# Self-attention's value product in column tiles, with the probabilities divided by GpSimd ahead of their transposes

### Which function is being tuned?

```python
def sdpa(q, k, v):                       # per head: q, k, v are 100 x 8
    scores = jnp.einsum('bid,bjd->bij', q, k) * SCALE
    probs = jax.nn.softmax(scores, axis=2)
    return jnp.einsum('bij,bjd->bid', probs, v)
...
def attention(x, ctx, Wq, Wkv, Wo, bo):
    q = x @ Wq
    k, v = jnp.split(ctx @ Wkv, 2, axis=-1)
    out = lowmem_attention(heads_to_batch(q), heads_to_batch(k), heads_to_batch(v))
    return batch_to_heads(out) @ Wo + bo
...
x = attention(ln32(x, ln1_s, ln1_b), ln32(x, ln1_s, ln1_b), Wq1, Wkv1, Wo1, bo1) + x
```

### Which lines change?

The sixteen value products of self-attention take the values as weights and the transposed probabilities as what streams, and write the result transposed, four heads side by side in the columns' quadrants. ScalarE copies the four quadrants to `pv`. The output projection is four accumulating products over `pv`, with `wo1` laid out to match (zero rows where `pv` holds nothing of this product). The transpose `osT` and its copy are gone. The row sums are taken group by group, and GpSimd multiplies each group of four heads by the reciprocals before it is transposed; the multiply of VectorE behind the product is gone. `y` becomes an alias of `x6`. Nearly all of `PLACES` is new, for all streams and passes.

```diff
-        ("probTs", 4, "act", "cross1"), ("os", 1, "dve", "cross1"), ("osT", 1, "act", "cross1"), ("outs", 1, "dve", "cross1")],
+        ("probTs", 4, "act", "cross1"), ("os", 1, "act", "cross1"), ("outs", 1, "dve", "cross1")],
...
-        wo1 = sb("wo1", [P, D])
+        wo1 = sb("wo1", [P, 4, D])
...
-        y = sb("y", [T, D])
+        y = x6
...
                         for g in range(4):
                             yield 77.5 + 1.5 * g
-                            pe.wait_ge(*nth("exps", g + 1))
+                            pe.wait_ge(*nth("probs", g + 1))
...
                         for h in range(H):
-                            last = mm(bank("os")[0:T, h * DH:(h + 1) * DH], probT[0:T, h, :], vs[:, h * DH:(h + 1) * DH], start=True, stop=True)
+                            g, j = h // 4, h % 4
+                            last = mm(bank("os")[32 * j:32 * j + DH, g * T:(g + 1) * T], vs[:, h * DH:(h + 1) * DH], probT[0:T, h, :],
+                                      start=True, stop=True)
                         last.then_inc(sem("os"), 1)
-                        yield 86
-                        transpose("osT", on["cross1"][:], D, T, *nth("os_out", 1))
                         yield 88
-                        project("outs", oT["cross1"][:], wo1[:], T, D, *nth("osT_out", 1))
+                        pe.wait_ge(*nth("os_out", 1))
+                        bank_free(pe, "outs")
+                        for g in range(4):
+                            last = mm(bank("outs")[0:T, 0:D], pv[:, g * T:(g + 1) * T], wo1[:, g, :], start=(g == 0), stop=(g == 3))
+                        last.then_inc(sem("outs"), 1)
...
                         yield 87
-                        move("osT", 0, oT["cross1"][:], bank("osT")[:, 0:T])
+                        act.wait_ge(*nth("os", 1))
+                        for j in range(4):
+                            q = slice(32 * j, 32 * j + DH)
+                            last = nc.scalar.activation(pv[q, :], bank("os")[q, 0:4 * T], ACT.Copy)
+                        last.then_inc(sem("os_out"), 1)
...
+                        def own_sums(g):
+                            dve.wait_ge(*nth("exps", g + 1))
+                            r = stat["cross1"][0:T, 32 + 4 * g:36 + 4 * g]
+                            link(v.tensor_reduce(r, sm[:, 4 * g:4 * g + 4, 0:T], AX.X, ALU.add))
+                            v.reciprocal(r, r).then_inc(sem("rsums"), 1)
+
...
+                            if g:
+                                yield 72.3 + 1.8 * g
+                                own_sums(g - 1)
                         yield 78.5
-                        sums("cross1", T, "s")
-                        yield 85
-                        dve.wait_ge(*nth("rsums", 1))
-                        dve.wait_ge(*nth("os", 1))
-                        v.tensor_tensor(on["cross1"][:].rearrange("p (h d) -> p h d", d=DH), bank("os")[0:T, 0:D].rearrange("p (h d) -> p h d", d=DH),
-                                        wide(stat["cross1"][0:T, 32:48], DH), ALU.mult).then_inc(sem("os_out"), 1)
+                        own_sums(3)
...
+                        for g in range(4):
+                            yield 73 + 1.8 * g
+                            pool_eng.wait_ge(*nth("rsums", g + 1))
+                            d = sm[:, 4 * g:4 * g + 4, 0:T]
+                            g_ = stat["cross1"][0:T, 32 + 4 * g:36 + 4 * g]
+                            nc.gpsimd.tensor_tensor(d, d, g_.unsqueeze(2).to_broadcast([T, 4, T]), ALU.mult).then_inc(sem("probs"), 1)
...
+def _by_quadrant(w):
+
+    out = np.zeros((4, P // 4, 4, D), w.dtype)
+    out[:, :DH] = w.reshape(4, 4, DH, D).transpose(1, 2, 0, 3)
+    return out.reshape(P, 4, D)
```

More of the change, by code:

```diff
@@ L236 @@
                 [0.2, 12, 50, 58],
-                [1.2, 3.762, 49.618, 57.418]),
+                [1.2, 3.762, 45.214, 53.014]),
             "cross1": (
@@ L242 @@
                 [19.85, 32, 44.15, 56.3],
-                [37.561, 56.818, 73.826, 82.197]),
+                [52.414, 62.222, 77.724, 83.532]),
             "stacks1": (
                 [77.7, 89.1, 100.5, 111.9],
-                [63.026, 66.626, 70.226, 74.426]),
+                [58.622, 62.822, 68.814, 72.414]),
             "keys2": (
                 [105],
-                [78.026]),
+                [66.422]),
         },
@@ L292 @@
                  45.35, 50, 66, 69, 72, 73.8, 75.6, 77.4, 78.2, 79.7, 81.2, 82.7, 87],
[5 rows of a table removed]
[5 rows of a table added]
             "prep1": (
                 [0.6, 46, 48, 50, 53, 55, 57],
[1 row of a table removed]
[1 row of a table added]
             "local": (
                 [2, 29, 31, 34.5, 36.5, 38.5, 40.5, 41, 43, 45, 47, 49, 51, 68],
-                [6.857, 33.491, 36.205, 40.597, 42.825, 46.027, 47.561, 50.099, 52.165, 53.471, 54.741, 56.845,
-                 58.406, 80.935]),
+                [6.857, 31.825, 33.791, 38.095, 40.699, 44.387, 44.947, 45.507, 46.777, 48.218, 49.661, 52.166,
+                 54.767, 80.669]),
             "keys2": (
                 [98.7, 100.7, 102.7],
-                [26.573, 30.376, 66.022]),
+                [55.881, 58.663, 62.716]),
         },
@@ L334 @@
                 [3, 5.5, 8, 14, 16, 18, 20, 22, 24, 26, 28, 33.8, 35.8, 37.2, 37.8, 39.2, 39.8, 41.2, 42.5, 60],
-                [3.299, 8.626, 10.31, 17.858, 19.266, 20.674, 22.174, 26.483, 27.89, 29.298, 31.309, 39.474, 41.702,
-                 43.086, 44.372, 45.405, 46.438, 47.54, 49.074, 62.195]),
[2 rows of a table added]
             "prep1": (
                 [13, 47, 49, 51],
-                [4.599, 12.052, 14.957, 23.582]),
[1 row of a table added]
             "cross1": (
-                [58, 61],
-                [56.434, 58.659]),
[2 rows of a table added]
             "keys2": (
                 [99.5, 101.5, 103.5],
-                [63.026, 65.931, 68.833]),
[1 row of a table added]
         },
@@ L351 @@
                 [0.2, 12, 50, 58],
-                [0, 23.83, 45.341, 52.541]),
+                [0, 18.994, 45.416, 52.616]),
             "local": (
@@ L360 @@
                 [7, 12.5, 24, 30, 35.5, 47],
-                [7.594, 14.794, 19.03, 22.63, 29.727, 41.741]),
+                [7.594, 15.394, 21.394, 24.994, 30.236, 54.416]),
             "cross1": (
                 [14],
-                [18.394]),
+                [14.794]),
             "maxima2": (
                 [22.55, 36.5, 50.45, 64.4],
-                [23.23, 28.777, 39.134, 65.931]),
+                [20.794, 27.394, 36.468, 44.216]),
             "stacks1": (
                 [77.7, 89.1, 100.5, 111.9],
-                [58.317, 69.391, 85.268, 97.39]),
+                [59.93, 72.814, 84.511, 97.143]),
             "maxima1": (
                 [19.85, 32, 44.15, 56.3],
-                [67.179, 81.115, 91.543, 100.99]),
+                [68.281, 80.364, 95.604, 100.743]),
             "keys2": (
                 [105],
-                [76.971]),
+                [91.459]),
         },
@@ L531 @@
         "sync": {
+            "prep1": (
+                [0.2, 12, 50, 58],
+                [0, 16.337, 55.066, 62.266]),
+            "local": (
+                [0],
+                [0.6]),
             "final": (
                 [0.3, 37],
-                [0, 73.352]),
-            "prep1": (
-                [0.2, 12, 50, 58],
-                [1.8, 24.414, 51.945, 59.145]),
-            "local": (
-                [0],
-                [2.4]),
+                [1.8, 72.301]),
             "queries2": (
                 [5],
-                [4.673]),
+                [5.249]),
             "stacks2": (
                 [7, 12.5, 24, 30, 35.5, 47],
-                [8.561, 16.361, 20.214, 43.434, 44.034, 48.345]),
+                [9.137, 18.137, 21.737, 47.266, 47.866, 51.466]),
             "cross1": (
                 [14],
-                [15.761]),
+                [25.337]),
             "maxima2": (
                 [22.55, 36.5, 50.45, 64.4],
-                [23.814, 32.951, 42.053, 93.101]),
+                [25.937, 32.814, 42.36, 64.066]),
             "stacks1": (
                 [77.7, 89.1, 100.5, 111.9],
-                [67.897, 79.704, 94.301, 106.957]),
+                [68.523, 83.855, 95.308, 105.377]),
             "maxima1": (
                 [19.85, 32, 44.15, 56.3],
-                [74.376, 88.588, 102.667, 112.1]),
+                [76.742, 88.126, 102.281, 109.246]),
             "keys2": (
                 [105],
-                [98.523]),
+                [98.908]),
         },
@@ L567 @@
                  30.9, 31.85, 32.8, 33.75, 34.7, 35.65, 36.6, 37.55, 38.5, 39.45, 40.4, 41.35, 42.3, 43.25, 44.2,
[7 rows of a table removed]
[7 rows of a table added]
             "prep1": (
                 [8, 9, 45, 47, 49, 52, 54, 56],
[1 row of a table removed]
[4 rows of a table added]
+            "final": (
+                [0.4, 0.8, 1.2, 3.5, 6, 8, 16, 18, 20, 21.3, 22.6, 29, 30.3, 31.6, 33.5],
```

(170 more changed lines are left out.)

### What did one profiled run look like?

How to read it: one execution, slowest core, us unless ns; L and a number is a source line. 1 busy time by engine, 2 the same in 40 slices (tenths; PEclk the granted TensorE clock), 3 DMA queues, 4 the chain that set the end, 5 groups by cost and what they waited for, 6 DMA issues and landing times. The chain is left out here.

```text
span 3954.6 us, 117477 instructions
## 1 busy us (share of the span) xinstructions
PE 3635.4 (92%) x45824; PEld 2648.3 (67%) x45824; DVE 3031.7 (77%) x7110; ACT 2330.0 (59%) x5089; POOL 1310.0 (33%) x1898
## 2 busy tenths in 40 slices
PE   4789999999999999999999999999999999999987
PEld 3566776767676666676666777666767666667654
DVE  2678788777888777788787878777778877787753
ACT  0356666666666656666666656566666666666663
POOL 2433333333333333334333334333333333333210
PEclk9999999999999999999999999999999999999997
DMA  2343333443333343433433433343333344343332
GB/s 71 76 99 106 99 88 97 114 103 99 103 84 102 109 114 88 111 86 100 107 108 98 110 98 88 98 113 101 101 100 87 98 114 114 88 115 88 97 84 48
DMA packets 229109, 385.96 MB, mean 98 GB/s; under 512 B 120310, under 2 KB 129384, under 8 KB 228444
## 3 DMA queue, kind: packets, MB, share of 16 engines
q1 hardware_dynamic: 228700, 379.48, 36.3%
HBM read 301.58 MB, written 77.53 MB: 96 GB/s over the span
## 5 line engine op out<-in xcount | busy, mean ns | idle before, releaser
L1928 ACT ACTIVATE prob<-unit 128x400 f32<-128x400 f32 x3072 | 1429.2, 502 | 697.6 <-PE unit L1612 573.4
L2117 DVE TENSOR_REDUCE mx<-rowmax 128x1 f32<-128x481 f32 (+3 forms) x2496 | 1545.8, 648 | 148.2 <-PE rowmax L1581 140.1
L1612 PE MATMUL unit<-q_stack,k_stack 128*128 128x200 bf16 x6144 | 933.9, 255 | 106.9 <-PEq L2451 75.1
L1581 PE MATMUL rowmax<-khi,q_rows 128*128 128x481 bf16 (+3 forms) x2496 | 841.8, 374 | 86.2 <-DVE mx L2117 54.1
L1612 PEld LDWEIGHTS unit<-q_stack,k_stack 128*128 128x128 bf16 x6144 | 539.0, 100 | 454.0 <-issue 191.1
L1627 PE MATMUL pv_acc<-prob,v_aug 128*9 128x100 f32 x24576 | 683.7, 255 | 6.2 <-issue 4.2
L1627 PEld LDWEIGHTS pv_acc<-prob,v_aug 128*9 128x9 f32 x24576 | 508.3, 92 | 208.9 <-issue 125.0
L1581 PEld LDWEIGHTS rowmax<-khi,q_rows 128*128 128x128 bf16 (+1 forms) x2496 | 240.1, 101 | 290.3 <-DVE mx L2117 147.2
L2370 POOL TENSOR_TENSOR kf<-kf,khi 128x481 f32<-128x481 f32 (+1 forms) x192 | 211.8, 1103 | 376.5 <-ACT kf L1896 373.4
L2374 POOL TENSOR_TENSOR klo<-kf,kmid 128x481 bf16<-128x481 f32 (+1 forms) x192 | 211.7, 1103 | 15.4
L2398 POOL TENSOR_TENSOR kbd<-rope_a,rope_b 64x101 f32<-64x101 f32 x512 | 203.0, 396 | 40.1
(11 more groups left out here) (198 smaller groups left out, 6011.6 us busy)
## 6 DMA issues: line engine op xcount, KB each, us to landing
k_stack<-k_parts SPq DMA_DIRECT2D x1536, 90.2 KB, 3.3
ctxT<-in_ctxT SPq DMA_DIRECT2D x160, 722.0 KB, 5.4
k_parts<-khi SPq DMA_DIRECT2D x64, 361.0 KB, 2.6
k_parts<-kmid SPq DMA_DIRECT2D x64, 361.0 KB, 3.3
k_parts<-klo SPq DMA_DIRECT2D x64, 361.0 KB, 3.6
ctxN<-in_ctx_main SPq DMA_DIRECT2D x32, 704.0 KB
q_stack<-q_parts SPq DMA_DIRECT2D x768, 12.5 KB
q_stack<-mrow SPq DMA_DIRECT2D x128, 0.8 KB
```

The lines of the kernel that those rows point to most:

```text
L1581: mm(rowmax[0:w, n % 2, 0:cw], flat[:, t * P:t * P + w], kpart[L, "hi"][:, at:at + cw], start=True, stop=True).then_inc(sem(f"max{L}_score ...
L1612: last = mm(unit[:, u % 2, i * 2 * T:(i + 1) * 2 * T], k_stack[:, p, at:at + P], qs[:, 2 * p * T:2 * (p + 1) * T], start=True, stop=True)
L1928: nc.scalar.activation(prob[u % PROBS][:], unit[:, u % 2, 0:GROUP * T], ACT.Exp, scale=scale).then_inc(sem(f"prob{L}"), 1)
L2117: v.tensor_reduce(mx[L][0:w, t, s:s + 1], rowmax[0:w, n % 2, 0:K_CUTS[s][1]], AX.X, ALU.max).then_inc(sem(f"max{L}_read"), 1)
```

### How long did it take before?

| | |
|---|---|
| median of 3 runs | 3973.16 us (3956.94 to 3977.08) |
| profiled execution | 3958.8 us, span 3954.6 us |
| granted TensorE clock, mean | 0.961 |
| PE busy | 3635.4 us, 92% |
| PEld busy | 2648.3 us, 67% |
| DVE busy | 3031.7 us, 77% |
| ACT busy | 2330.0 us, 59% |
| POOL busy | 1310.0 us, 33% |

### What was predicted before the run?

TensorE was taken to bound the loop, busy 104.5 of 112 us. Saving 1.7 us per batch gave 54 us over 32, less 5 us lost near the edge: 3973 - 49 = 3924 us, range 3878 to 3970.

### Faster or slower?

The edit saved 2.9% of the run time.

The changed kernel took 3851.52 us (median of 4 runs, 3850.16 to 3857.54) against 3971.35 us for the kernel before on the same chip (4 runs, 3956.94 to 3977.08). The ratio is 0.9707, 95% interval 0.9678 to 0.9735: about 120 us or 2.9% faster, where 49 us were forecast and 3878 us was the low end of the forecast's range.

A forecast was written before the change was run, and what follows sets the result against it.

The forecast's parts named there:

- the new order: Whole loop: the new order has room to start the lengthened self-attention chain earlier; 5 us of the 54 us still lost.
- What bounds the kernel: Loop, mid-run: TensorE bounds it, busy 104.5 of 112 us at a granted clock of 1.00.
- The work taken from TensorE: Self-attention, per batch: product saves 2.13 us, transpose 0.25 us, projection adds 0.69 us; net 1.7 us, 54 us over 32.
- the rest of TensorE's work keeps its speed: TensorE outside the changed rows: no change of speed counted, granted clock read as 1.00; nothing in the sum.
- the chain near the edge: Behind the product, before the loop's edge: four serial copies, 2.0 us, and a longer projection; 5 us taken as lost.
- waits that the change does not name: TensorE's idle time in the loop: said to lie in waits the change does not name; no gain counted.
- Division on GpSimd: Self-attention, ahead of the transposes: four multiplies of 0.97 us or less, off the bound, GpSimd busy 40 of 112 us.
- The way to the other side: Near the edge: copies and GpSimd wait idle TensorE, score-bank waits worsen 2 us a batch; about 3985 us, no own chance.

### Why was the prediction wrong?

The kernel went from 3971.35 to 3851.52 us, a ratio of 0.9707 (0.9678 to 0.9735), where 3924 us was forecast with a range of 3878 to 3970 us. The direction was right and the gain was more than twice the 49 us forecast.

**The main cause.** The turned value product made the kernel faster together with the new order; neither did it alone. With everything of the change kept but the product left as it was, the kernel took 3971.03 us, a ratio of 1.0005 to the kernel before: in the new order the turning is worth 3.0%, some 118 us, twice its own time. In the old order, with the projection placed behind the copies, all of the new work took 3929.24 us, a ratio of 0.9923: some 31 us, half of its own time.

Of the 118 us about 60 us is work that TensorE no longer does. Some 46 us is the clock: the old product keeps TensorE for 2.9 us with 32 loads of 100x100 weights and streams eight columns after each, and the granted clock fell to half shortly behind it, so that the gated layer took 1.27 us for 0.82 us and a value piece 1.91 us for 1.10 us. Streaming 64 columns in place of eight, with the same loads and a product of nearly the same length (95.0 us in all against 97.4), took the ratio from 1.0005 to 0.9890 and the half-clock time from 450.7 to 303.8 us. What is left, some 12 us, stands beside a shorter gap at the edge between two passes of the loop (84.7 us in all with 64 columns, 64.7 us in the changed kernel) and 21 us less half-clock time; it wasn't tested by itself.

The 46 us are the price of the thin product's clock in the new order. Against the kernel before, half-clock time fell only from 312.6 to 282.6 us; even if all of those 30 us were work that takes twice its time, the clock gave no more than 15 us there (an estimate).

**What bounds the kernel.** The forecast said that TensorE bounds the loop. That held roughly: in the changed kernel it is busy 107.41 of 112 us mid-run. But in the old order only 31 of the 60 us taken from it came back. Its busy time holds room of its own: with the new work the score products last 258 ns on average in either order, and yet they are busy 24 us less in the new one, where they overlap more.

**The work taken from TensorE.** Forecast was 1.7 us a batch, 54 us in all: product down by 2.13 us, a transpose of 0.25 us gone, projection up by 0.69 us. (The forecast's own 2.93 less 0.78 is 2.15 us, which leaves the 1.7 us as it is.) Measured was 60.2 us: product from 97.0 to 28.6 us, transpose 9.2 us, projection from 16.9 to 34.3 us. This step was right within 6 us; most of the 6 is the old projection, which took 0.53 us a batch (16.9/32) where one instance of 0.38 us was read. The Trainium skill, page "TensorE: Matmul & The Clock Gate", section "Part 3: Packing small matmuls — row/col tiling", says that products in different column groups of the array run at the same time. The trace is in line with it, 32 instructions of 253 ns each taking 0.87 us together; how much of that is the column groups and how much the narrower weights, 8 columns for 100, no run here shows.

**The steps that failed.** The forecast put all that lies outside the rows of the change at a loss of 5 us. It was a gain of some 60 us (120 less 60.2), and two terms of the sum failed in it: the speed of TensorE's other work, put at nothing, and the new order, put at a loss of 5 us. By the profiles the first is worth some 18 us against the kernel before; what is left goes to the order and wasn't split further.

**The first: the rest of TensorE's work keeps its speed.** The forecast priced the rows that the change touches and took all others as they were. By the two profiles the others took 18.1 us less (78.3 less 60.2), first of all the value pieces (120.1 to 106.3 us) and the gated layer (38.3 to 28.6 us), some of which stand behind the product. It read a granted clock of 1.00 in one stretch of 112 us and didn't ask what the mean of 0.961 was made of. In the kernel before, half-clock time was 312.6 us. Part of it lies at the loop's edge, but 16 stretches in 27 passes of the loop began 108.8 to 111.9 us after the edge, within some 5 us of the start of the thin product; with the product not turned in the new order there were 18, and none with 64 columns or in the changed kernel. The rows of the kernel before told it: the value pieces that stand in part behind the product took 307 ns on average where the same form elsewhere took 279 ns. The Trainium skill, same page, section "Part 1: The HAM clock gate (the "warmup" mystery)", says that the activity monitor's gate has two levels and follows how busy the array has lately been. The clock records here agree on the levels, 0.5 and 1.0. They also show that a TensorE which the page of the profile calls busy can lose the clock all the same: with the product not turned it was busy all through the 4 us ahead of the fall.

**The second: the new order.** The forecast took 5 us as lost to the chain near the edge and said that TensorE's idle time lies in waits that the change does not name. In truth the order was worth 2.2%, some 86 us, with the new work: the new work in the old order, with the projection placed behind the copies, took 3929.24 us, a ratio of 0.9923. With the old product it was worth nothing: 1.0005 with the rest of the change kept, and 1.0145 (4025.04 us) with all of the old work, at half-clock times of 450.7 and 487.1 us. So the two gains aren't a sum. The new order cut TensorE's waits for the row maxima from 54.1 us in the kernel before to 11.9 us in the changed one, while those for the query rows rose from 27.4 to 45.9 us. With the thin product in it, half-clock time was 138 us (450.7) and 174 us (487.1) above the kernel before, and the order won nothing. Right behind the product the clock fell about as often in both orders (18 and 16 stretches). In the run of 1.0005 the excess lay in the last microseconds of the passes (102 us at half clock from 113 us after the edge on, against 27 us in the kernel before) and 3 to 20 us behind the edge (68 against 20 us). Why it lay there wasn't shown, and the busy part of what the order gives with the new work (42 us) was not taken apart.

**Division on GpSimd.** Forecast as off the bound: right for the changed kernel. Without the four multiplies it took 3849.08 us, a ratio of 0.9716 (0.9690 to 0.9741), the same as with them. In the old order TensorE waited 8.5 us in all for them. And with the product not turned, in the new order, the sums by groups and the division on GpSimd took the ratio from 1.0145 to 1.0005, some 55 us: with the four sums in one block TensorE waited 25.5 us for a step of VectorE that stood behind them. The rest of that gain wasn't taken apart.

**The way to the other side.** The forecast named the serial copies and a worse order as what could turn the sign, at 3985 us. The mechanism is real: with the projection 2 us too early in the old order, TensorE waited 40.6 us in all for the copies and the kernel took 3961.96 us, a ratio of 0.9996, the whole gain gone. In the changed kernel this wait is 3.8 us, since other work stands between.

### What carries over to other kernels?

A product that streams few columns behind large weight loads can cost more than its rows: look for half-clock stretches behind it and for rows of one form that run slower there, and price those in. Turn such a product so that the narrow operand is the weights and the long one streams; if it can't be turned, streaming more columns under the same loads may already win back the clock, here 46 us for one changed slice. In a kernel whose order is a table, new work and new order are to be judged together: each alone gave 0.8% or nothing here, both 2.9%.

### What did the runs show of the hardware that was not expected?

- The granted clock fell to half while TensorE was busy without a pause: 2.9 us of 32 weight loads of 100x100, eight columns streamed after each, about 1 us of other products, then 0.57 as the mean of each of the two windows from 1184 to 1188 us.
- Streaming 64 columns for eight under f32 loads of 100x100 cost no time: 32 instructions took 2.96 us for 2.91 us, 95.0 us in all for 97.4 us.
- The gap at the loop's edge was 2.67 to 2.75 us in most passes of the kernels whose pass ended in a projection on TensorE, and 2.00 to 2.05 us in most passes of the changed kernel, which ends in a value product; seven of the 32 gaps in the kernel before were 3.4 us or more. The last instruction alone doesn't decide it: the kernel before and the new work in the old order, with the projection placed late, end in a value product too, and the latter's gaps were 2.3 to 2.9 us in most passes. The cause stays open.
